# Loading x by whole rows, and moving the weight loads and the K projection of a transformer layer on eight cores

### Which function is being tuned?

```
def attn(h, Wq, Wk, Wv, Wo):            # h: 2 x 4096 x 2048
    qf, kf = h @ Wq.T, h @ Wk.T          # rank 64, the same for all 16 heads
    scores = einsum('hr,bir,bjr->bhij', ones(16, 64), qf, kf)
    a = softmax(scores)
    v = heads(h @ Wv.T)                  # 16 heads of 128
    return merge(a @ v) @ Wo.T
def ffn(x, W1, W2, W3):                  # hidden 8192
    return fwht(silu(x @ W1.T) * (x @ W3.T)) @ W2.T
x = x + attn(layernorm(x), ...)
x = x + ffn(layernorm(x), ...)
```

### Which lines change?

x lies in SBUF token by token instead of in four column blocks, so a partition's row is one piece. As column blocks no longer become free one after the other, the Wo loads move behind the product with x, in 16 pieces between the Wv loads. The q/k weights are loaded once chunk 0 has landed, and centred in slot 5 instead of slot 1. The K products start in slot 6 instead of 2, two per slot up to slot 9. At the end of the stage the normalizations of chunks 0 and 1 move behind the maxima, and the last K product ahead of one score.

```diff
-        y_tok = carve(R0, BF16, 4, NJ, 512)
+        y_tok = carve(R0, BF16, NJ, D)
...
-                e.dma_start(out=y_tok[:, :, jc, :],
-                            in_=xT[jc, :, :].rearrange("p (b t) -> p b t", b=4, t=512)).then_inc(s_x[jc], 16)
+                e.dma_start(out=y_tok[:, jc, :], in_=xT[jc, :, :]).then_inc(s_x[jc], 16)
...
-            e.wait_ge(s_ay, 20)
-            load_wo(0)
-            load_wo(1)
-            e.wait_ge(s_ay, 24)
-            load_wo(2)
-            load_wo(3)
-            e.wait_ge(s_ay, 28)
+            e.wait_ge(s_ay, 32)
             load_wv(2)
             load_wv(3)
             for i in range(4, 16):
-                if i == 6:
-                    e.wait_ge(s_ay, 32)
+                load_wo(i - 4)
                 e.wait_ge(s_v, i - 3)
                 load_wv(i)
+            for c in range(12, 16):
+                load_wo(c)
...
-            e.dma_start(out=wqk_f.rearrange("p c q -> p (c q)"), in_=wqkH[:, :]).then_inc(s_wqk, 16)
             e.dma_start(out=idt[:, :], in_=idt_in[:, :]).then_inc(s_idt, 16)
             e.dma_start(out=h64p[:, :], in_=h64p_in[:, :]).then_inc(s_idt, 16)
+            e.wait_ge(s_x[0], 16)
+            e.dma_start(out=wqk_f.rearrange("p c q -> p (c q)"), in_=wqkH[:, :]).then_inc(s_wqk, 16)
...
-            e.wait_ge(s_ay, 32)
+            e.wait_ge(s_v, 6)
             for ic in range(3):
                 load_xb(ic)
... ScalarE
-                if slot % 2 == 1 and slot >= 3:
+                if 7 <= slot < 11:
+                    k_scale(2 * slot - 14)
+                    k_scale(2 * slot - 13)
+                if slot % 2 == 1 and slot >= 11:
                     k_scale(slot - 3)
                     k_scale(slot - 2)
-                if slot % 4 == 3 and slot >= 7:
+                if slot == 8:
+                    kf_evict(0)
+                if slot % 4 == 3 and slot >= 11:
                     kf_evict((slot - 7) // 4)
... VectorE
+                if hf == 0:
+                    norm(0)
                 e.wait_ge(s_tr, hf + 1)
...
-                if slot == 1:
+                if slot == 5:
                     center()
...
             row_max0(NJ - 7)
-            norm(0)
             row_max0(NJ - 6)
             row_max0(NJ - 5)
-            norm(1)
... TensorE
-                if slot == 1:
+                if slot == 5:
                     center_mean()
-                if slot >= 2:
+                if slot == 8:
+                    k_transpose(0)
+                if 6 <= slot < 10:
+                    k_tok(2 * slot - 12)
+                    k_tok(2 * slot - 11)
+                if slot >= 10:
                     k_tok(slot - 2)
-                if slot % 4 == 2 and slot >= 6:
+                if slot % 4 == 2 and slot >= 10:
                     k_transpose((slot - 6) // 4)
...
             score0(NG - 2, 0)
+            k_tok(NJ - 1)
             score0(NG - 2, 1)
-            k_tok(NJ - 1)
```

### Where does the old version spend its time?

How to read it: one execution, slowest core, us unless ns; L and a number is a source line. 1 busy time by engine, 2 the same in 40 slices (tenths; PEclk the granted TensorE clock), 3 DMA queues, 4 the chain that set the end, 5 groups by cost and what they waited for, 6 DMA issues and landing times.

```text
span 1973.2 us, 24996 instructions; the slowest of 8 cores (1970.7 to 1973.2 us)
## 1 busy us (share of the span) xinstructions
PE 1916.3 (97%) x10012; PEld 886.0 (45%) x10012; DVE 497.6 (25%) x716; ACT 299.5 (15%) x493; POOL 135.9 (7%) x248
## 2 busy tenths in 40 slices
PE   5679999999999999999999999999999999999999
PEld 5534444444444444444444444444444334444445
DVE  7994605000552111111111111111113330000000
ACT  5752031011001111111111111111112220000000
POOL 4000000000000000000000000000001010010100
PEclk9989999999999999999999999999999999999999
DMA  9930009542965999999999999999989566491940
GB/s 156 158 53 1 1 1 168 118 77 43 218 187 91 96 79 98 102 94 79 100 102 94 76 102 102 91 79 103 102 61 139 76 117 140 95 161 43 152 97 30
DMA packets 87152, 191.49 MB, mean 97 GB/s; under 512 B 24320, under 2 KB 41984, under 8 KB 84352
## 3 DMA queue, kind: packets, MB, share of 16 engines
q0 software_dynamic: 47424, 134.23, 46.7%
q1 hardware_dynamic: 34368, 46.87, 27.9%
q10 hardware_dynamic: 5248, 8.78, 1.7%
HBM read 286.33 MB, written 16.78 MB: 154 GB/s over the span
## 4 chain that ended last, share of the span: by engine, by line
PE 93%; DVE 4%; DMA 2%; issue 1%; POOL 0%; ACT 0%; DVEq 0%; another core or an unknown queue 0%; ACTq 0%; POOLq 0%
PE pp L871 23%; PE pp L857 22%; PE pp L882 20%; PE pp L769 8%; PE pp L798 6%; PE pp L813 6%; PE pp L759 3%; DVE bn L468 3%; PE pp L931 3%; DMA arena<-xT 2%; PE pp L839 1%; PE pp L826 1%; PE pp L690 1%; DVE mx L481 1%; PE pp L667 0%
## 5 line engine op out<-in xcount | busy, mean ns | idle before, releaser
L871 PE MATMUL pp<-arena 128*128 128x512 bf16 x2048 | 463.4, 379 | 0.0
L857 PE MATMUL pp<-arena 128*128 128x512 bf16 x2048 | 462.9, 379 | 0.0
L882 PE MATMUL pp<-arena 128*128 128x512 bf16 x1792 | 392.3, 379 | 0.2 <-DVE arena L595 0.2
L857 PEld LDWEIGHTS pp<-arena 128*128 128x128 bf16 x2048 | 200.3, 98 | 241.7
L871 PEld LDWEIGHTS pp<-arena 128*128 128x128 bf16 x2048 | 197.7, 98 | 247.3 <-issue 13.2
L882 PEld LDWEIGHTS pp<-arena 128*128 128x128 bf16 x1792 | 172.7, 98 | 217.3 <-issue 13.6
L595 DVE TENSOR_TENSOR arena<-arena,pp 128x512 bf16<-128x512 bf16 x128 | 88.1, 688 | 601.3 <-PE pp L871 601.3
L401 ACT ACTIVATE arena<-pp 128x512 bf16<-128x512 f32 x128 | 76.4, 597 | 785.9 <-PE pp L857 785.9
L769 PE MATMUL pp<-arena 128*128 128x512 bf16 x768 | 167.8, 379 | 0.0
L769 PEld LDWEIGHTS pp<-arena 128*128 128x128 bf16 x768 | 74.5, 98 | 91.7 <-issue 3.4
L798 PE MATMUL pp<-arena 128*128 128x512 bf16 x512 | 110.7, 379 | 0.0
(11 more groups left out here) (85 smaller groups left out, 974.5 us busy)
## 6 DMA issues: line engine op xcount, KB each, us to landing
arena<-w1H POOLq DMA_DIRECT2D x64, 512.0 KB, 9.3
arena<-w3H POOLq DMA_DIRECT2D x64, 512.0 KB, 8.4
arena<-w2H POOLq DMA_DIRECT2D x64, 512.0 KB, 7.0
arena<-xT POOLq DMA_DIRECT2D x32, 512.0 KB, 51.6
arena<-arena SPq DMA_DIRECT2D x120, 128.0 KB, 13.1
arena<-wvH POOLq DMA_DIRECT2D x16, 512.0 KB, 5.5
arena<-woH POOLq DMA_DIRECT2D x4, 2048.0 KB, 24.9
arena<-xT SPq DMA_DIRECT2D x8, 1024.0 KB, 6.6
```

Of the source, the lines that this page charges most:

```text
L857: mm = e.matmul(bank[u % 2], w1_sb[a % 4][:, c, :], y2[:, c, tt * 512:(tt + 1) * 512], start=(c == 0), stop=(c == 15))
L871: mm = e.matmul(bank[2 + u % 2], w3_sb[a % 4][:, c, :], y2[:, c, tt * 512:(tt + 1) * 512], start=(c == 0), stop=(c == 15))
L882: mm = e.matmul(bank[4 * (p % 2) + tc], hp[:, b, (4 * tg + tc) * 128:(4 * tg + tc + 1) * 128], w2_sb[q % 16][:, b % 4, :], start=(b == 0), ...
```

### How long did it take before?

| what | value |
|---|---|
| time, median of 3 | 1974.13 us (1974.1 to 1974.72) |
| profiled execution: time / span of its slowest core | 1974.8 / 1973.2 us |
| PE busy over the span | 1916.3 us (97%) |
| PE busy in 16 to 32 / 96 to 112 us | 12.90 / 9.44 of 16 us |
| VectorE busy in 96 to 112 us | 15.48 of 16 us |
| statistics of chunk 0 / 11 / 31 start | 12.70 / 50.36 / 117.08 us |
| transposes of chunk 4 start | 27.27 us |
| first transposed score (L690) starts | 128.71 us |
| x loads: size, median time to landing | 512 KB each, 51.6 us |

### What was predicted before the run?

VectorE was taken as the limit in the stage loading x once scores exist, with PE gapless from 144 us. 8.5 us lost by slot 11, less 1.5 back, made 7 us slower: 1981 us, 8 in 10 between 1975 and 1986.

### Faster or slower?

The edit cost 0.7% of the run time.

The changed kernel takes 1988.38 us against 1974.72 us before in the same session: ratio 1.007 (95% interval 1.0055 to 1.0084), 13.7 us slower. The ratios here leave disturbed executions out; the times are medians of all executions, which lie within 0.5 us of the medians of the undisturbed ones, and for the run that centres early the time is the median of its three undisturbed ones.

The account below looks back on a forecast made before the run.

Parts of the forecast that it names:

- this chain: Stage loading x, from chunk 6's transposes: eviction, scales, K pair, next transposes in series, 5.5 us per slot against VectorE's 3.3.
- VectorE would not catch up: Stage loading x, once scores exist: VectorE is the limit, later delays stay; slot 11's statistics at 59 instead of 50.36, 8.5 us lost.
- the rounds: Slots 7, 8, 9 of the stage loading x: about 5.5, 6.6 and 5.9 us, third score near 57.9.
- The start: Before the K chain: first chunk near 8.5 us, chunk 4 transposed at 24, transposes of chunk 6 near 34.9.
- The rest of the chain: Behind chunk 4's transposes: mean 5.15 us, subtraction 2.29, two K products 1.05 each.
- The gain at the end: End of the stage: two normalizations of about 0.7 us leave the chain, a K product moves forward; 1.5 us back.
- The Wo pieces between the Wv loads: After the stage: output weights, needed only after sixteen Wv blocks, cost nothing; PE runs without gaps from 144 us.

### Why the prediction had the right mechanism and too small a loss

**The main cause.** Stage one takes one chunk of x per slot. The change lets the first K products start only in slot 6 and then ties each pair to the slot's own transposes: transposes, eviction, scales, next pair, next transposes, one behind the other. The first scores come 14 to 17 us later and VectorE stands idle 14.3 us before its first three maxima. From slot 11 on it is busy almost without a gap, so of the 14.9 us by which that slot's statistics are late only 1.0 is made up by slot 31. Put alone into the kernel before, this order of the K products made it 14.7 us slower, with 14.4 us of the same waits. With the old order, the early centring and the early load of the q/k weights put back into the changed kernel, the waits went and the time was 1971.62 us, 2.9 us under the kernel before. The forecast named this chain and that VectorE would not catch up; both held.

**The step that failed: the rounds were priced with TensorE's durations at the higher clock.** A round goes from one chunk's transposes to the next, with a pair of K products in it. The forecast took 2.10 us for a pair and 5.5, 6.6 and 5.9 us for slots 7, 8 and 9, a sum of 18.0 us; measured were 6.41, 8.12 and 6.85, a sum of 21.4 us. The pairs of these slots took 3.29 to 3.36 us, where the pair of slot 6 took 1.95 for the same 32 products. The granted clock, as a share of full speed, was 1.00 over the pair of slot 6 (35.5 to 37.3 us) and 0.55, 0.54 and 0.56 over the three stretches of the slow ones (40.6 to 43.7, 47.8 to 51.5 and 55.1 to 58.4 us), so these ran mostly at the lower of its two levels, 1.2 and 2.4 GHz. TensorE had stood waiting 2.2 to 2.8 us for the scales ahead of each.

With 20 extra transposes in each of those waits the pairs took 1.95 us at a clock of 1.00, the three rounds 16.85 us, and the kernel 1982.79 us. The lower clock thus cost 4.5 us in these rounds and 5.0 to 5.6 us of the kernel's time. At the higher clock the forecast's rounds would have been 1.15 us too long, which hid a part of the miss; net it was short by 3.4 us here, the largest part of the 6.7 us that it lacked (7 us forecast, 13.7 measured). The profile before had a hint: in its slice of 32 to 48 us the granted clock was already 0.79, and one K product, at 40.96 us, took 1.76 us instead of the usual 1.05.

The Trainium skill, page "TensorE: Matmul & The Clock Gate", section "What's actually happening", says that the throttled state is the default and that activity releases it. The run with the extra transposes agrees: more work, shorter time, 1.00 instead of 0.60 to 0.62.

**The start was forecast 2.4 us early.** Chunk 6's transposes were put at 34.9 us and came at 37.31. Most of this stands before the K chain begins: chunk 4 was transposed at 25.97 us, after a wait for its load, instead of the forecast 24. Chunk 0 did come early (9.36 us, forecast 8.5), but behind it the q/k weights took 12.1 us to land instead of 6.5, and the statistics of chunks 2 and 3 started 4.4 and 5.2 us behind their predecessors. So the load, moved away from chunk 0, held up these two instead: with the weights loaded first and centred early, in the same layout of x, chunk 0 came 3.7 us later (13.06 us), but chunk 3 only 6.7 us behind chunk 1 (16.60 to 23.28) instead of 9.6 (12.87 to 22.47). Chunk 4 was transposed at 26.98 us there, again after a wait for its load, so the later load was worth about 1 us at chunk 4 (25.33 and 26.07 us in two more kernels that load the weights late). The rest of the chain matched: mean 5.25, subtraction 2.29, first pair 1.95 us.

**The gain at the end was forecast at 1.5 us and was 0.2.** From the last statistics to the first transposed score it was 11.63 us before (117.08 to 128.71) and 11.42 after (130.90 to 142.32). Two normalizations of 0.81 us no longer stand ahead of VectorE's last maxima, but it now waits 0.24, 0.24 and 0.61 us for the last scores. That the forecast was nonetheless nearly right behind slot 11 is luck: the delay shrank by 1.25 us in all, 1.0 of it before the last statistics, mostly because two waits for x were gone.

**What held besides.** The Wo pieces between the Wv loads cost nothing: the 512 Wv matmuls take 110.67 us in both kernels. x by whole rows and the remaining changes are a gain of about 3 us once the K order is put back.

**How the loss divides.** Scaling ahead of the eviction in four slots gave 12.0 us back (1976.42 us), and that includes the clock, since the pairs from the second on then took 2 us; loading and centring the q/k weights early, with the K products still from slot 6, gave 4.4 us (1984.01 us). The parts overlap and do not add up: with the scales first the rounds were shorter and TensorE's clock was 0.99 to 1.00 from 39 to 50 us, both at once.

### What carries over to other kernels?

When work is put off and then caught up in pairs, the catch-up runs at the length of its whole loop through all engines, not at the sum of the work; walk one round in program order before counting on it, and look first for an operation that sits in the loop only by its place in an engine's program (here the eviction ahead of the scales, 12 us). Ask also which engine is full right behind the catch-up: a delay of its first input is paid in full. And price TensorE's bursts between waits at both of its clock levels.

### What did the hardware show that was not expected?

- In the changed kernel, bursts of about 4 us behind waits of 2.2 to 2.8 us had a granted clock of 0.60 to 0.62, while the lighter stretch between two of them (44.5 to 48 us, TensorE busy 0.73 of 3.5 us) shows 0.97. Twenty transposes, 1.28 us, in each wait held the clock at 1.00.
- The wait just ahead of a burst does not decide its clock alone. With the q/k weights centred early, a pair of K products behind a wait of 2.25 us took 3.48 us (clock 0.52 from 38.0 to 41.2 us) and one behind a wait of 2.24 us took 1.95 us (clock 1.00 from 52.4 to 54.3 us). What made the difference stays open.
- A load of 1 MB on another queue, issued when the x loads were already queued, took 12.1 us to land instead of 6.5. The chunks beside it came 4.4 and 5.2 us apart, 9.6 us for two; with the load ahead of them, in the same layout, the same two took 6.7 us.
- With pieces of a whole row the x loads moved more at a lower DMA share: 169 and 171 GB/s at 1.04 in 64 to 80 and 80 to 96 us, against 164 at 1.17 and 154 at 1.13 before.
